# Staging the weights of a two-layer attention tower in late-used buffers, and starting the first gathers among the weight loads

## The chip, the cores and the metric

One NeuronCore of a Trainium2 chip. The metric is device time in microseconds (us) of one execution. The engines are TensorE (PE; its weight loads are PEld), VectorE (DVE), ScalarE (ACT), GpSimd (POOL) and SyncE (SP, which here only issues DMAs). Each engine works through its own instruction stream in order; the streams meet at semaphores.

## The reference, cut to what matters

```python
h = weight[token_ids]                                  # 128 sequences x 128 tokens, 256 wide, float32
h = h + attention(layernorm(h), Wq, bq, Wk, bk, Wv, bv, Wo, bo)      # 16 heads of 64, causal band of 64
h = h + ffn(layernorm(h), Wq2, Wk2, Wv2, Wo2, Wff)     # 16 heads of 16, two l2 norms, gelu
```

Attention adds a bias to q, k and v, and `bo` to its output. The second layer multiplies its attention output by `Wo2`, normalizes, multiplies by `Wff`, normalizes again and applies gelu.

## The kernel before, in words

The 128 sequences come in 32 groups of four (512 tokens). A software pipeline spreads the work of one group over four iterations of eight steps: a table `AT` (line 46) says at which step, counted from the group's own iteration, each kind of work falls. The Python loop `iterations` (line 277) writes out iterations -1 to 33 for every engine, so there is no loop on the chip. Iteration -1 holds only the front of group 0: its token indices and four gathers of table rows (step 0, lines 303 to 307 on SP and 395 to 402 on POOL), the layer norm (step 1 `first_norm`, line 656, and lines 403 to 411; step 2 `normed`, line 527), the transposes `xT` (step 3), and three products of each of steps 4 to 7, one each for k, q and v (k0, q0, v0 in step 4, up to k3, q3, v3 in step 7). A product is six matmuls of 512 columns; ACT then takes the float16 high part out of PSUM (`taken`, line 475) and DVE the low part (`rest`, line 596). Iteration 0 begins with `for_max` of group 0 (line 821), the first scores.

The products share four PSUM banks, `RG`. A table `BANK`, worked out in Python for the steady state, gives each product its bank, and `job` (line 757) waits until DVE has finished with what was on that bank before. In iteration -1, k1 takes the bank of q0, k2 that of q1, q2 that of k2, k3 that of q2, and q3 that of v2.

Every matrix is held as a float16 high part and a float16 low part. So ahead of the pipeline stands a set-up. SP loads nine weights and four biases (lines 286 to 297), all counted on one semaphore `w_in`, into tiles that serve later as q, k and oT buffers of the first groups. ACT waits for all 13 loads (line 461), then writes the high parts; DVE writes the low parts (lines 573 to 590); PE transposes `Wo2` (line 736), multiplies it by `Wff` (line 741), multiplies the bias `bv` by `Wo` in 16 small matmuls (line 744), and spreads `bv Wo + bo` over all partitions (line 747), from where DVE copies it to `c_all` (line 589). POOL builds masks and identities (lines 339 to 368) and then waits on `w_bias` (line 455), which `c_all` completes, before it enters iteration -1. PE's `pe.wait_ge(w_bias, 5)` (line 748) is the same.

On POOL, `res1` (line 453) adds `c_all` to the rows of a second gather, four times for each group. Two waits of one engine in a row are separated by a `sem_inc` on a semaphore that nobody reads (`pool_past` on POOL).

Of the kernel before, what the change touches and what calls it, by code (L numbers as in the profile page):

```python
# [8 lines left out]
ALU = mybir.AluOpType  # L9
# [10 lines left out]
def tower_kernel(nc, tok, table, wq, bq, wk, bk, wv, bv, wo, bo, wq2, wk2, wv2, wo2, wff, out):  # L20
    P = 128
# [84 lines left out]
    with ctx:  # L106
# [100 lines left out]
        w_in = sem("w_in")  # L207
        w_split = sem("w_split")
        w_tmp = sem("w_tmp")
        w_ps = sem("w_ps")  # L210
        w_bias = sem("w_bias")
# [73 lines left out]
        def _(sp):  # L285
            for i, w in enumerate((wq, wk, wv)):
                sp.dma_start(st_w1[i], w.rearrange("(c p) n -> p c n", p=P)).then_inc(w_in, 16)
            sp.dma_start(st_wo, wo.rearrange("(c p) n -> p c n", p=P)).then_inc(w_in, 16)
            for i, w in enumerate((wq2, wk2, wv2)):
                sp.dma_start(st_w2[i], w.rearrange("(c p) n -> p c n", p=P)).then_inc(w_in, 16)  # L290
            sp.dma_start(st_wo2, wo2.rearrange("(c p) n -> p c n", p=P)).then_inc(w_in, 16)
            sp.dma_start(st_wff, wff.rearrange("(c p) n -> p c n", p=P)).then_inc(w_in, 16)
            with nc.allow_non_contiguous_dma(reason="biases, once"):
                for i, b in enumerate((bq, bk)):
                    sp.dma_start(bias_qk[:, i, :], b.rearrange("(c p) -> p c", p=P)).then_inc(w_in, 16)
                sp.dma_start(bv_col[:], bv.rearrange("(c p) -> p c", p=P)).then_inc(w_in, 16)
            sp.dma_start(bo_row[:], bo.rearrange("(a n) -> a n", a=1)).then_inc(w_in, 16)
# [40 lines left out]
        def _(pool):  # L338
# [24 lines left out]
            nc.gpsimd.memset(ones_row[:], 1.0).then_inc(consts, 1)  # L363
            nc.gpsimd.memset(v2n[:], 0.0).then_inc(consts, 1)
            nc.gpsimd.memset(v_lo[:, :, :, HD:VW], 0.0).then_inc(consts, 1)
            nc.gpsimd.memset(v_hi[:, :, :, HD:HD + 1], 1.0).then_inc(consts, 1)
            nc.gpsimd.memset(v_hi[:, :, :, HD + 1:VW], 0.0).then_inc(consts, 1)
            nc.gpsimd.memset(qk2[:], 0.0).then_inc(qk2_zero, 1)

            def iteration(it, live):  # L370
                for s in range(STEPS):
# [23 lines left out]
                    if s == 0 and -1 in live:  # L395
# [64 lines left out]
        def _(act):  # L460
            act.wait_ge(w_in, 16 * 13)
            for i in range(3):
                nc.scalar.activation(w1_hi[:, i], st_w1[i], ACT.Copy, scale=WS).then_inc(w_tmp, 1)
            nc.scalar.activation(wo_hi[:], st_wo, ACT.Copy, scale=WS).then_inc(w_tmp, 1)
            for i in range(3):
                nc.scalar.activation(w2_hi[:, i], st_w2[i], ACT.Copy, scale=WS).then_inc(w_tmp, 1)
            nc.scalar.activation(wf_hi[:, :, 0:D], st_wo2, ACT.Copy, scale=WS).then_inc(w_tmp, 1)
            nc.scalar.activation(bias_qk[:], bias_qk[:], ACT.Copy, scale=WS).then_inc(w_bias, 1)
            act.wait_ge(w_ps, 3)
            for c in range(DC):  # L470
                nc.scalar.activation(st_wf[:, c], RG[:, c, 0:D], ACT.Copy).then_inc(w_bias, 1)
            act.wait_ge(w_bias, 3)
            nc.scalar.activation(wf_hi[:, :, D:2 * D], st_wf, ACT.Copy, scale=WS).then_inc(w_tmp, 1)

            def taken(it, kind, d, n):
# [58 lines left out]
            def iteration(it, live):  # L534
                for s in range(STEPS):
# [28 lines left out]
                    if s == 2 and -1 in live:  # L564
                        normed(it, -1, 2)
                        normed(it, -1, 3)

            iterations(nc.scalar, iteration)


        @block.vector
        def _(dve):
            for n, (lo, st, hi) in enumerate(
                    [(w1_lo[:, i], st_w1[i], w1_hi[:, i]) for i in range(3)] + [(wo_lo[:], st_wo, wo_hi[:])]
                    + [(w2_lo[:, i], st_w2[i], w2_hi[:, i]) for i in range(3)]
                    + [(wf_lo[:, :, 0:D], st_wo2, wf_hi[:, :, 0:D])]):
                dve.wait_ge(w_tmp, n + 1)
                nc.vector.scalar_tensor_tensor(out=lo, in0=st, scalar=WS, in1=hi, op0=ALU.mult,
                                               op1=ALU.subtract).then_inc(w_split, 1)
            dve.wait_ge(w_ps, 1)  # L580
            for c in range(DC):
                nc.vector.tensor_copy(wo2T[:, c], AB[:, c, 0:D]).then_inc(w_split, 1)
            dve.wait_ge(w_tmp, 9)
            nc.vector.scalar_tensor_tensor(out=wf_lo[:, :, D:2 * D], in0=st_wf, scalar=WS, in1=wf_hi[:, :, D:2 * D],
                                           op0=ALU.mult, op1=ALU.subtract).then_inc(w_split, 7)
            dve.wait_ge(w_ps, 4)
# [354 lines left out]
```

## Time and profile before

| | |
|---|---|
| median of 3 runs | 3055.16 us (3054.36 to 3055.97) |
| the profiled execution's own time | 3054.31 us |
| its span, first to last instruction | 3052.6 us |
| mean granted TensorE clock | 0.990 of 2.4 GHz |
| instructions | 90439 |

The span is what the trace covers; the execution's own time holds 1.7 us more, around it. An instruction's row gives its start and duration in us (ns where marked); L400 is line 400 of the kernel. "SPq" is SP's issue of a DMA, not the transfer. In brackets stands how long the engine was idle before, and what released it.

### The profile page before, as it was taken

The numbers are of one execution on the slowest core, as the hardware profiler recorded it, in microseconds if no ns is written. First come the engines' busy times: TensorE is split into PE (matmuls) and PEld (weight loads), VectorE is DVE, ScalarE is ACT, GpSimd is POOL, SyncE is SP. The second block draws the span as 40 slices with busy tenths as digits, with TensorE's granted clock in tenths as the row PEclk, the third lists the DMA queues.
The fourth block names the chain that finished last, engine by engine and source line by source line (L and its number), as shares of the span: only waits on it lengthen the run. The fifth ranks groups of instructions, "written<-read, shape, count | busy, mean of one in ns | idle before, by whom it ended". The sixth has DMA issues, their size and how long they took to land. (4 is left out here: it accounts for less than half of the span.)

```text
span 3052.6 us, 90439 instructions
## 1 busy us (share of the span) xinstructions
PE 2912.2 (95%) x37582; PEld 1873.7 (61%) x37582; DVE 2325.7 (76%) x3949; ACT 1816.6 (60%) x3340; POOL 1945.0 (64%) x2105
## 2 busy tenths in 40 slices
PE   3999999999999999999999999999999999999985
PEld 1566666666666666666666666666666666666652
DVE  2677877778878778877778778777877777777774
ACT  2456656666656666656666655666655666655654
POOL 2666666666666666666666666666666666666661
PEclk8999999999999999999999999999999999999997
DMA  2022122222122222122221122222212222222212
GB/s 86 9 47 52 33 54 50 50 50 50 36 50 50 50 50 50 38 49 50 50 50 50 36 50 50 52 48 50 42 45 50 57 45 48 43 43 50 50 43 49
DMA packets 315992, 145.68 MB, mean 48 GB/s; under 512 B 283841, under 2 KB 302530, under 8 KB 315586
## 3 DMA queue, kind: packets, MB, share of 16 engines
q1 hardware_dynamic: 303298, 106.34, 16.3%
q0 software_dynamic: 12288, 33.57, 3.8%
q8 instruction: 299, 4.90, 0.6%
q14 instruction: 107, 0.88, 0.1%
HBM read 39.20 MB, written 16.78 MB: 18 GB/s over the span
## 5 line engine op out<-in xcount | busy, mean ns | idle before, releaser
L391 POOL TENSOR_TENSOR e_lo<-e_f,e_hi 128x1024 f16<-128x1024 f32 x256 | 545.4, 2130 | 22.0
L559 ACT ACTIVATE e_f<-scores 128x1024 f32<-128x1024 f32 x256 | 262.9, 1027 | 283.8 <-PE scores L843 269.9
L490 ACT ACTIVATE q_hi<-ring,bias_qk 128x512 f16<-128x512 f32 x256 | 176.1, 688 | 387.8 <-PE ring L727 387.8
L727 PE MATMUL ring<-xT_hi,w_hi 128*128 128x512 f16 x1024 | 389.6, 380 | 4.1 <-DVE k_lo L615 1.6
L727 PE MATMUL ring<-xT_lo,w_hi 128*128 128x512 f16 x1024 | 389.6, 380 | 0.0
L727 PE MATMUL ring<-xT_hi,w_lo 128*128 128x512 f16 x1024 | 389.6, 380 | 0.0
L377 POOL TENSOR_SCALAR_AFFINE_SELECT e_f<-e_f 128x1024 f32<-128x1024 f32 x256 | 282.0, 1102 | 159.3 <-ACT e_f L559 158.7
L615 DVE SCALAR_TENSOR_TENSOR q_lo<-ring,bias_qk,q_hi 128x512 f16<-128x512 f32 x256 | 191.9, 750 | 160.9 <-ACT q_hi L490 158.6
L708 DVE TENSOR_REDUCE neg_max<-scores 128x8 bf16<-128x1024 f32 x256 | 312.5, 1221 | 2.6 <-PE scores L871 1.9
L671 DVE TENSOR_REDUCE sum<-f 128x8 f32<-128x1024 f32 x256 | 309.5, 1209 | 4.8 <-ACT f L524 4.8
L693 DVE TENSOR_REDUCE neg_max<-scores 128x8 bf16<-128x1024 f32 x256 | 310.8, 1214 | 0.5 <-PE scores L835 0.5
L388 POOL CAST e_hi<-e_f 128x1024 f16<-128x1024 f32 x256 | 265.5, 1037 | 50.4 <-POOL e_f L382 50.4
L727 PE MATMUL ring<-wo_hi,oT_hi 128*128 128x256 f16 x1024 | 279.1, 273 | 0.9 <-DVE oT_lo L625 0.9
L727 PE MATMUL ring<-wo_hi,oT_lo 128*128 128x256 f16 x1024 | 279.1, 273 | 0.0
L727 PE MATMUL ring<-wo_lo,oT_hi 128*128 128x256 f16 x1024 | 279.1, 273 | 0.0
L414 POOL TENSOR_TENSOR rstd<-rstd,pow_half 128x1 f32<-128x1 f32 x128 | 72.1, 563 | 321.7 <-DVE rstd L653 321.7
L524 ACT ACTIVATE f<-scores 128x1024 f32<-128x1024 f32 x256 | 263.1, 1028 | 10.7 <-issue 5.4
L490 ACT ACTIVATE k_hi<-ring,bias_qk 128x512 f16<-128x512 f32 x256 | 176.0, 687 | 141.3 <-PE ring L727 141.3
L615 DVE SCALAR_TENSOR_TENSOR k_lo<-ring,bias_qk,k_hi 128x512 f16<-128x512 f32 x256 | 192.2, 751 | 88.0 <-ACT k_hi L490 87.7
L620 DVE TENSOR_TENSOR v_lo<-ring,v_hi 128x512 f16<-128x512 f32 x256 | 177.0, 692 | 103.1 <-ACT v_hi L493 103.1
L727 PE MATMUL ring<-v_hi,e_hi 128*128 128x66 f16 x2048 | 216.2, 195 | 32.8 <-issue 32.6
L493 ACT ACTIVATE v_hi<-ring 128x512 f16<-128x512 f32 x256 | 152.9, 597 | 155.8 <-PE ring L727 155.8
(149 smaller groups left out, 8560.7 us busy)
## 6 DMA issues: line engine op xcount, KB each, us to landing
h<-h SPq DMA_DIRECT2D x32, 512.0 KB, 3.5
out_dram<-y SPq DMA_DIRECT2D x32, 512.0 KB, 2.8
rows<-in_L_tok_weight_dram,idx POOLq DMA_INDIRECT x128
res<-in_L_tok_weight_dram,idx POOLq DMA_INDIRECT x128, 2.8
qk2T<-qk SPq DMA_TRANSPOSE x128, 4.3
q_hi<-in_L_attn_Wq_dram SPq DMA_DIRECT2D x1, 1024.0 KB
q_lo<-in_L_attn_Wk_dram SPq DMA_DIRECT2D x1, 1024.0 KB
k_hi<-in_L_attn_Wv_dram SPq DMA_DIRECT2D x1, 1024.0 KB
```

The source lines that it names most:

```text
L377: nc.gpsimd.affine_select(out=ef, in_=ef, compare_op=ALU.is_ge, fill=0.0, base=0, pattern=[[0, 2 * C4], [1, P]], channel_multiplier=-1).th ...
L388: nc.gpsimd.tensor_copy(e_hi[:, w % 2].rearrange("p b c n -> p (b c n)"), e_f[:, w % 2].rearrange("p b c n -> p (b c n)")).then_inc(e_h, 1)
L391: nc.gpsimd.tensor_tensor(e_lo[:, w % 2].rearrange("p b c n -> p (b c n)"), e_f[:, w % 2].rearrange("p b c n -> p (b c n)"), e_hi[:, w % 2 ...
L490: nc.scalar.activation(hi[:, n], b, ACT.Identity, bias=bias_qk[:, w, n:n + 1]).then_inc(high[kind], 1)
L524: nc.scalar.activation(f[:, t % 2, c].rearrange("p (b m) n -> p b (m n)", b=2), EF[:], ACT.Exp, scale=SCALE2).then_inc(f_exp, 2)
L559: nc.scalar.activation(e_f[:, w % 2].rearrange("p b c n -> p b (c n)"), AB[:], ACT.Exp, scale=SCALE1).then_inc(e_exp, 1)
L615: nc.vector.scalar_tensor_tensor(out=lo[:, n], in0=b, scalar=bias_qk[:, w, n:n + 1], in1=hi[:, n], op0=ALU.add, op1=ALU.subtract).then_inc ...
L620: nc.vector.tensor_tensor(v_lo[:, t, hs, 0:HD], b.rearrange("p (h d) -> p h d", d=HD), v_hi[:, t, hs, 0:HD], ALU.subtract).then_inc(done[k ...
L671: nc.vector.tensor_reduce(out=sum2[:, t % 2, c * 8:(c + 1) * 8], in_=f[:, t % 2, c], op=ALU.add, axis=AX.X).then_inc(f_sum, 1)
L693: nc.vector.tensor_reduce(out=neg_max[:, w % 2], in_=AB[:].rearrange("p b (c n) -> p b c n", c=C4), op=ALU.max, axis=AX.X, negate=True).th ...
L708: nc.vector.tensor_reduce(out=neg_max2[:, v % 2], in_=EF[:].rearrange("p b (c n) -> p b c n", c=4), op=ALU.max, axis=AX.X, negate=True).th ...
L727: ins = MM(dst, x, w, start=n == 0, stop=n == 3 * len(a) - 1, skip_group_check=True)
```

## The change

The weights are loaded into other tiles, which the pipeline reaches later: `Wq` and `Wk` into `f`, `Wv` into `e_f`, `Wo` into `qk2T`, the rest into `y`, `z2`, `h3` and `square`. Each load, or each group of loads that are used together, has a semaphore of its own. SP first issues the indices of group 0, then the loads in the order Wk, Wq, Wo2, Wff, Wv, bq, bk, Wo, bv, bo and the three of the second layer. POOL issues the four gathers as soon as the masks and identities are built, and its other constants come after them. The set-up work is cut into pieces `highs`, `lows` and `setup`: piece 0 stands ahead of iteration -1, the others at the ends of its steps (ACT: `Wo` after step 4, the three second-layer weights after 5, `Wo2` and `Wo2 Wff` after 6; DVE: `Wv` in step 1, `Wo` after 4, `c_row` and the second-layer weights after 6, `c_all` and the last after 7; PE: `bv Wo` after step 5, the spread of `c_row` after 7). Every first use waits for its own piece. `for_max` and `res1` wait for `c_ok`; in `res1` this wait, and a `sem_inc` ahead of it, are issued every time.

```diff
-        st_w1 = [flat32(x[:], "p c n -> p (c n)").rearrange("p (c n) -> p c n", c=DC) for x in (q_hi, q_lo, k_hi)]
-        st_wo = flat32(k_lo[:], "p c n -> p (c n)").rearrange("p (c n) -> p c n", c=HC)
...
+        early = f[:].rearrange("p t c m n -> p (t c m n)")
+        st_w1 = [x.rearrange("p (c n) -> p c n", c=DC) for x in
+                 (early[:, 0:2048], early[:, 2048:4096], e_f[:].rearrange("p w b c n -> p (w b c n)"))]
...
         def _(sp):
-            for i, w in enumerate((wq, wk, wv)):
-                sp.dma_start(st_w1[i], w.rearrange("(c p) n -> p c n", p=P)).then_inc(w_in, 16)
...
-            sp.wait_ge(qk2_zero, 1)
+            def load_weights():
+                def w_rows(w):
+                    return w.rearrange("(c p) n -> p c n", p=P)
+
+                for i, w in ((1, wk), (0, wq)):
+                    sp.dma_start(st_w1[i], w_rows(w)).then_inc(w1_in[i], 16)
+                sp.dma_start(st_wo2, w_rows(wo2)).then_inc(wo2_in, 16)
+                sp.dma_start(st_wff, w_rows(wff)).then_inc(wff_in, 16)
+                sp.dma_start(st_w1[2], w_rows(wv)).then_inc(w1_in[2], 16)
+                with nc.allow_non_contiguous_dma(reason="biases, once"):
+                    for i, b in enumerate((bq, bk)):
+                        sp.dma_start(bias_qk[:, i, :], b.rearrange("(c p) -> p c", p=P)).then_inc(bqk_in, 16)
+                    sp.dma_start(st_wo, w_rows(wo)).then_inc(wo_in, 16)
+                    sp.dma_start(bv_col[:], bv.rearrange("(c p) -> p c", p=P)).then_inc(bv_in, 16)
+                sp.dma_start(bo_row[:], bo.rearrange("(a n) -> a n", a=1)).then_inc(bo_in, 16)
+                for i, w in enumerate((wq2, wk2, wv2)):
+                    sp.dma_start(st_w2[i], w_rows(w)).then_inc(w2_in, 16)
+                sp.wait_ge(qk2_zero, 1)
...
                         sp.dma_start(idx[:], tok[:, bass.ds(it * T + T, T)]).then_inc(idx_in, 16)
+                        if it == -1:
+                            load_weights()
...
             nc.gpsimd.memset(pow_half[:], -0.5).then_inc(consts, 1)
-            nc.gpsimd.memset(ones_row[:], 1.0).then_inc(consts, 1)
...
-            nc.gpsimd.memset(qk2[:], 0.0).then_inc(qk2_zero, 1)
+            pool.wait_ge(consts, 2)
+
+            def other_constants():
+                nc.gpsimd.memset(ones_row[:], 1.0).then_inc(consts, 1)
...
+                nc.gpsimd.memset(qk2[:], 0.0).then_inc(qk2_zero, 1)
...
                                 in_offset=bass.IndirectOffsetOnAxis(ap=idx[:, t:t + 1], axis=0)).then_inc(gathered, 16)
+                        if it == -1:
+                            other_constants()
...
                         pool.wait_ge(gathered2, count(it, 16 * T, d, 16 * T))
+                        pool.sem_inc(pool_past, 1)
+                        pool.wait_ge(c_ok, 1)
                         nc.gpsimd.tensor_tensor(res1[:, t], res1[:, t], c_all[:], ALU.add).then_inc(res1_ok, 1)
 
-            pool.wait_ge(w_bias, 5)
...
         def _(act):
-            act.wait_ge(w_in, 16 * 13)
...
+            def highs(n):
+
+                if n == 0:
+                    for i in (1, 0):
+                        act.wait_ge(w1_in[i], 16)
+                        nc.scalar.activation(w1_hi[:, i], st_w1[i], ACT.Copy, scale=WS).then_inc(w1_high, 1)
+                    act.wait_ge(wo2T_ps, 1)
+                    nc.scalar.activation(wo2T, AB[:, :, 0:D], ACT.Copy).then_inc(wo2T_ok, 1)
+                    act.wait_ge(w1_in[2], 16)
+                    nc.scalar.activation(w1_hi[:, 2], st_w1[2], ACT.Copy, scale=WS).then_inc(w1_high, 1)
+                    act.wait_ge(bqk_in, 32)
+                    nc.scalar.activation(bias_qk[:], bias_qk[:], ACT.Copy, scale=WS).then_inc(bqk_ok, 1)
+                elif n == 1:
+                    act.wait_ge(wo_in, 16)
+                    nc.scalar.activation(wo_hi[:], st_wo, ACT.Copy, scale=WS).then_inc(wo_high, 1)
...
+                    if it == -1 and s in (4, 5, 6):
+                        highs(s - 3)
+
+            highs(0)
             iterations(nc.scalar, iteration)
...
         def _(dve):
...
+            def lows(n):
+
+                if n == 0:
+                    for j, i in enumerate((1, 0)):
+                        dve.wait_ge(w1_high, j + 1)
+                        low(w1_lo[:, i], st_w1[i], w1_hi[:, i]).then_inc(w1_ok, 1)
+                elif n == 1:
+                    dve.wait_ge(w1_high, 3)
+                    low(w1_lo[:, 2], st_w1[2], w1_hi[:, 2]).then_inc(w1_ok, 1)
...
+                    if it == -1 and s == 1:
+                        lows(1)
+                    if it == -1 and s in (4, 6, 7):
+                        lows({4: 2, 6: 3, 7: 4}[s])
+
+            lows(0)
             iterations(nc.vector, iteration)
...
-            pe.wait_ge(consts, 7)
-            pe.wait_ge(cstep, 13)
-            pe.wait_ge(w_in, 16 * 13)
...
-            pe.wait_ge(w_bias, 5)
+            def setup(n):
+
+                if n == 0:
+                    pe.wait_ge(cstep, 3)
+                    pe.wait_ge(wo2_in, 16)
...
+                elif n == 1:
+                    pe.wait_ge(wo_in, 16)
+                    pe.wait_ge(bv_in, 16)
+                    for c in range(HC):
+                        ins = MM(AB[0:1, 0, 0:D], bv_col[:, c:c + 1], st_wo[:, c], start=c == 0, stop=c == HC - 1)
+                    ins.then_inc(c_ps, 1)
+                else:
+                    pe.wait_ge(c_row_ok, 1)
...
+                    if n == 0 and it - d == 0:
+                        pe.wait_ge(w1_ok, 1 if kind == "k" else 2)
...
+                if w == 0 and it - d == 0:
+                    pe.wait_ge(c_ok, 1)
...
+                    if it == -1 and s in (5, 7):
+                        setup((s - 3) // 2)
+
+            setup(0)
             iterations(nc.tensor, iteration)
```

## Rows read from the trace of the kernel before

**Rows 1.** The page: busy time, share of the span and instructions.

```profile
PE 2912.2 (95%) x37582; PEld 1873.7 (61%) x37582; DVE 2325.7 (76%) x3949; ACT 1816.6 (60%) x3340; POOL 1945.0 (64%) x2105
```

**Rows 2.** Waits of the whole span: engine, line, releaser; us in total, times, longest.

```profile
POOL rows L400 <- DVE c_all L589: 35.0, 1, 35.0
ACT w_hi L463 <- DMA rows<-in_L_attn_bo_dram: 16.9, 1, 16.9
```

**Rows 3.** Timeline, first 60 us: start, us, engine and line, what, idle before.

```profile
0.80 0.45 SPq L287 DMA_DIRECT2D q_hi<-in_L_attn_Wq_dram  x1
...
3.22 4.03 SPq L290 DMA_DIRECT2D oT_hi<-in_L_ffn_Wq_dram  x1
...
5.22 0.10 POOL L362 MEMSET pow_half<- 128x4 f32 x1
...
6.68 2.14 POOL L368 MEMSET qk<- 128x2080 f16 x1
...
42.45 0.42 DVE L589 COPY c_all<-scores 128x256 f32<-128x256 f32 x1 [0.85 <-PE scores L747]
43.87 1.23 POOL L400 DMA_INDIRECT rows<-in_L_tok_weight_dram,idx  x1 [35.05 <-DVE c_all L589]
...
47.90 0.95 POOL L400 DMA_INDIRECT rows<-in_L_tok_weight_dram,idx  x1 [0.30 <-issue]
50.79 1.41 DVE L660 BATCH_NORM_STATS2 st<-rows 128x6 f32<-128x256 f32 x4 [7.91 <-DMA rows<-in_L_tok_weight_dram,idx]
...
55.18 2.07 ACT L531 ACTIVATE xn<-rows,shift,rstd 128x256 f32<-128x256 f32 x4 [17.07 <-POOL shift L409]
```

**Rows 4.** SP's index loads (L307) and their time from issue to landing.

```profile
DMA to landing us min/median/max: 1.5/3.3/4.4
```

**Rows 5.** Windows: stretch, length, engines' busy us, PEclk, DMA share, GB/s (last).

```profile
7.00:12.00 5.00, 0.00 (x0) 0.00 (x0) 0.00 (x0) 0.00 (x0) 1.82 (x2) 1.00 1.03 403
12.00:16.60 4.60, 0.00 (x0) 0.00 (x0) 0.00 (x0) 0.00 (x0) 0.00 (x0) 1.00 1.10 365
16.60:19.00 2.40, 0.00 (x0) 0.00 (x0) 0.00 (x0) 0.00 (x0) 0.00 (x0) 1.00 0.70 7
...
48.00:49.00 1.00, 0.00 (x0) 0.00 (x0) 0.00 (x0) 0.00 (x0) 0.85 (x1) 0.50 0.44 131
...
65.60:65.80 0.20, 0.20 (x2) 0.03 (x1) 0.00 (x0) 0.20 (x1) 0.00 (x0) 0.64 0.00 0
```

**Rows 6.** Lines by form, 17 to 60 us: count, busy us, mean ns, idle before.

```profile
L578 DVE SCALAR_TENSOR_TENSOR w_lo<-q_lo,w_hi 128x2048 f16<-128x2048 f32 x1 | 2.3, 2284 | 0.0
...
L463 ACT ACTIVATE w_hi<-k_hi 128x2048 f16<-128x2048 f32 x1 | 1.9, 1893 | 0.0
...
L578 DVE SCALAR_TENSOR_TENSOR w_lo<-oT_hi,w_hi 128x512 f16<-128x512 f32 x3 | 1.9, 682 | 0.0
```

**Rows 7.** Timeline, 38 to 84 us: the bias products, k0, k2, q2, first scores.

```profile
38.35 2.29 PEld L744 LDWEIGHTS scores<-k_lo,bv_col 128*1 128x1 f32 x11 [0.30 <-issue]
...
59.84 0.61 PE L727 MATMUL ring<-xT_hi,w_hi 128*128 128x512 f16 x1 [1.41 <-DVE xT_lo L605]
...
71.03 0.39 PE L727 MATMUL ring<-xT_hi,w_hi 128*128 128x512 f16 x1 [0.27 <-DVE q_lo L615]
...
74.07 0.39 PE L727 MATMUL ring<-xT_hi,w_hi 128*128 128x512 f16 x1 [1.57 <-DVE k_lo L615]
...
81.43 0.39 PE L830 MATMUL scores<-ident_h,band 64*128 64x256 bf16 x4 [0.27 <-DVE q_lo L615]
```

**Rows 8.** Transposes of set-up (L736), then of all groups (L766): ns min/median/max.

```profile
L736 PE MATMUL scores<-ident,oT_hi x4: 421/421/445, 19.1 to 19.8; 128*128 128x128 f32 x4
L766 PE MATMUL ring<-ident,xn x256: 272/273/475, 56.4 to 2826.0; 128*128 128x128 f32 x128
```

**Rows 9.** The chain that ended last: issue gaps on POOL, behind L421 and L422.

```profile
3041.13 0.14 issue
...
3041.51 0.07 issue
```

More of the change, by code:

```diff
@@ L204, in tower_kernel @@
         RG = ctx.enter_context(nc.psum_tensor("ring", [P, 4, 512], F32))
[L207 to L211, printed above, removed]
+        w1_in = [sem(f"w1_in{i}") for i in range(3)]
+        wo_in = sem("wo_in")
+        w2_in = sem("w2_in")
+        wo2_in = sem("wo2_in")
+        wff_in = sem("wff_in")
+        bqk_in = sem("bqk_in")
+        bv_in = sem("bv_in")
+        bo_in = sem("bo_in")
+        w1_high = sem("w1_high")
+        w1_ok = sem("w1_ok")
+        wo_high = sem("wo_high")
+        wo_ok = sem("wo_ok")
+        w2_high = sem("w2_high")
+        w2_ok = sem("w2_ok")
+        wf_high = sem("wf_high")
+        wf_ok = sem("wf_ok")
+        wo2T_ps = sem("wo2T_ps")
+        wo2T_ok = sem("wo2T_ok")
+        wf_ps = sem("wf_ps")
+        wf_f = sem("wf_f")
+        bqk_ok = sem("bqk_ok")
+        c_ps = sem("c_ps")
+        c_row_ok = sem("c_row_ok")
+        c_ps2 = sem("c_ps2")
+        c_ok = sem("c_ok")
         consts = sem("consts")
@@ L460, in _ @@
         def _(act):
-            act.wait_ge(w_in, 16 * 13)
[L462 to L473, printed above, removed]
+            def highs(n):
[12 more added lines that the diff above has]
+                    nc.scalar.activation(wo_hi[:], st_wo, ACT.Copy, scale=WS).then_inc(wo_high, 1)
+                elif n == 2:
+                    act.wait_ge(w2_in, 48)
+                    for i in range(3):
+                        nc.scalar.activation(w2_hi[:, i], st_w2[i], ACT.Copy, scale=WS).then_inc(w2_high, 1)
+                else:
+                    nc.scalar.activation(wf_hi[:, :, 0:D], st_wo2, ACT.Copy, scale=WS).then_inc(wf_high, 1)
+                    act.wait_ge(wf_ps, 1)
+                    nc.scalar.activation(st_wf[:], EF[:, :, 0:D], ACT.Copy).then_inc(wf_f, 1)
+                    act.wait_ge(wf_f, 1)
+                    nc.scalar.activation(wf_hi[:, :, D:2 * D], st_wf[:], ACT.Copy, scale=WS).then_inc(wf_high, 1)
@@ L572, in _ @@
         def _(dve):
[L573 to L586, printed above, removed]
-            nc.vector.tensor_tensor(c_row[:], EF[0:1, 0, 0:D], bo_row[:], ALU.add).then_inc(w_split, 1)
@@ L588, in _, with low @@
-            dve.wait_ge(w_ps, 5)
-            nc.vector.tensor_copy(c_all[:], EF[:, 1, 0:D]).then_inc(w_bias, 2)
-            dve.wait_ge(consts, 7)
+            def low(lo, st, hi):
+                return nc.vector.scalar_tensor_tensor(out=lo, in0=st, scalar=WS, in1=hi, op0=ALU.mult, op1=ALU.subtract)
+            def lows(n):
[6 more added lines that the diff above has]
+                    low(w1_lo[:, 2], st_w1[2], w1_hi[:, 2]).then_inc(w1_ok, 1)
+                elif n == 2:
+                    dve.wait_ge(wo_high, 1)
+                    low(wo_lo[:], st_wo, wo_hi[:]).then_inc(wo_ok, 1)
+                elif n == 3:
+                    dve.wait_ge(c_ps, 1)
+                    dve.wait_ge(bo_in, 16)
+                    nc.vector.tensor_tensor(c_row[:], AB[0:1, 0, 0:D], bo_row[:], ALU.add).then_inc(c_row_ok, 1)
+                    for i in range(3):
+                        dve.wait_ge(w2_high, i + 1)
+                        low(w2_lo[:, i], st_w2[i], w2_hi[:, i]).then_inc(w2_ok, 1)
+                else:
+                    dve.wait_ge(c_ps2, 1)
+                    nc.vector.tensor_copy(c_all[:], AB[:, 1, 0:D]).then_inc(c_ok, 1)
+                    dve.wait_ge(wf_high, 1)
+                    low(wf_lo[:, :, 0:D], st_wo2, wf_hi[:, :, 0:D]).then_inc(wf_ok, 1)
+                    dve.wait_ge(wf_high, 2)
+                    low(wf_lo[:, :, D:2 * D], st_wf[:], wf_hi[:, :, D:2 * D]).then_inc(wf_ok, 1)
+                    dve.wait_ge(consts, 7)
@@ L773, in job @@
                     e, t = n // T, n % T
+                    if n == 0 and it - d == 0:
+                        pe.wait_ge(w1_ok, 3)
                     x = [[z[:, (it - d) % 2, i, t * P:(t + 1) * P] for z in (xT_hi, xT_lo)] for i in range(DC)]
@@ L816, in job @@
                     pe.wait_ge(done["z"], count(it, T, d, n + 1))
+                    if n == 0 and it - d == 0:
+                        pe.wait_ge(wf_ok, 2)
                     ins = product(b, [(zT_hi[:, c], zT_lo[:, c]) for c in range(DC)],
```

63 lines of the change are left out of this document (30 added, 33 removed).

## The prediction

> **What bounds the kernel now.** The page comes first: PE is busy for 95% of the span [rows 1], so in the steady state nothing beside PE matters, and this change takes no matmul out of it. What is left is the time in which PE cannot work yet. The waits of the whole span, longest first, show two single ones: POOL stood idle 35.0 us before its first gather, until DVE had copied `c_all`, and ACT 16.9 us until the last of 13 loads was in [rows 2]. The timeline of the first 60 us puts them in a row: loads from 0.80, `c_all` done at 42.87 (42.45 + 0.42), first gather at 43.87, fourth ended at 48.85, first layer norm at 50.79, its scaling `xn` at 55.18 [rows 3], first product k0 at 59.84 [rows 7]. So 59.84 us pass before the first product, and from the norm on the chain is 50.79 to 59.84, 9.05 us. Gathers and norm use no weight: about 37 us of the head is waiting that the data does not ask for.
>
> **The gathers.** POOL's constants up to `pow_half` end at 5.32 [rows 3]. The indices are now the first DMA, issued at about 0.80 as the first load was; even the slowest index load of the trace, 4.4 us [rows 4], would land them at 5.2. Before, 1.00 us passed from the release to the first gather, so it starts at 6.3. Four gathers took 43.87 to 48.85, 4.98 us, and the norm began 1.94 later: 11.3 and 13.2 if nothing disturbs them. That is one end: k0 at 13.2 + 9.05 = 22.3.
>
> What disturbs them is the loads, which fill the DMA engines from 7 to 16.6 us, at 403 and then 365 GB/s, and the biases up to 19.0 [rows 5]. Gathers alone moved 131 GB/s [rows 5]. No row shows the two together. If rows of both alternate, one of 16 engines moves 403/16 = 25 KB/us; a gather has 8 rows of 1 KB on it, each behind one weight row of 4 KB: 8 x 5/25 = 1.6 us instead of the 1.25 of their issue, 1.4 us over four. While Wo2 and Wff pass, their rows are 1 KB and this falls away, so I take 1.2: norm at 14.4, **k0 at 23.5**. The other end is that the gathers come behind all loads: 19.0, and 0.52 MB at 403 GB/s more, 1.3, make 20.3 and k0 at about 29.5. I take the near end because the engines were not behind with a gather in any row, and half the traffic then has small rows.
>
> **The weights must be there by then.** ACT writes the high parts of Wk, Wq and Wv, copies `Wo2` transposed and scales the bias before it comes to `xn`, which with k0 at 23.5 is due at 23.5 - 4.66 = 18.8 (4.66 from 55.18 to 59.84). The loads had moved 3.7 MB from 7.0 to 16.6 us out of 5.5, so 1.8 MB by 7.0 [rows 5]. In the new order Wk and Wq (2.1 MB) are in by 7.7, Wv (3.7 MB) by 11.7 and, with the gathers' 1.3 between, 13.0; two biases at 2.4/3 = 0.8 each follow [rows 5]; with 1 us to land, 15.6. SP's queue may stall at the biases, as it did for 4.03 us once [rows 3]; 3.2 us of margin remain. A high part of Wv is 1.9 us [rows 6], so ACT is free at about 16. On DVE the norm stands behind the low parts of Wk and Wq (2.3 each [rows 6]): Wq landed at 8.7, high part to 10.6, low part to 12.9, before 14.4. Wv's low part falls into the 5 us in which DVE waited for `xT_hi`. POOL's other constants take 3.5 us (5.32 to 8.82 [rows 3]) after the gathers, to 14.8, and the norm needs POOL only at 16.6. All this is hidden.
>
> **What comes back in iteration -1.** (a) Behind v1, PE multiplies `bv` by `Wo` in 16 matmuls. Their weight loads followed each other by 2.29/10 = 0.22 us at full clock [rows 7], so 3.6 us. Before, PE waited there 0.27 us for q1's bank ahead of k2 [rows 7]; 3.3 us are on the path. Under them lie ACT's and DVE's parts for Wo (1.9 and 2.3): k1 and q1 leave the ring later, but at k0 + 13.3, before PE is done at k0 + 14.4. (b) DVE's `c_row` and three low parts (0.4 + 1.9 [rows 6]) stand between v2 and k3, and the first scores now wait for the copy `c_all`, behind v3's low part. In the time from k0: v2 off DVE at 21.7, low parts to 24.0, k3, q3, v3 to 26.2 (0.75, 0.75, 0.69), copy to 26.6. Without (b) the scores would come at 21.6 + 3.3 = 24.9 (21.6 is 81.43 - 59.84 [rows 7]): 1.7 us more. Together **5.0 us**; at least 3, if DVE's parts slip into PE's waits (such as the 1.57 us before q2 [rows 7]), at most 9, if the bias products still run at half clock.
>
> **PE's clock.** The window column reads 1.00 for the whole beginning, but the transposes of the set-up took 421 ns at 19 us, against 272 in the rest [rows 8]: they ran at 1.2 GHz, and the column shows nothing before its first change. It was also at 0.50 from k0 until 65.7 [rows 5]: 14 matmuls at 0.43 us and not 0.22, which costs 2.9 us. PE's new work before k0, four transposes and `Wo2 Wff`, ends some us before `xT`, and PE is idle again between; I leave the cost as it is.
>
> **POOL's new wait** in `res1`, with a `sem_inc` ahead of it, comes 128 times. At the end of the span the gap ahead of an instruction was 0.14 us behind the `sem_inc` of line 421 and 0.07 behind the plain wait of line 424 [rows 9]; with 0.02 for the `sem_inc` itself 0.09 more, x 128 = 11.5 us of POOL, which is idle for a third of the span [rows 1]. I take 0; that idle time hides it.
>
> **The sum.** 59.84 - 23.5 = 36.3 saved, 5.0 returned: 31.3 us less. From the profiled execution's 3054.31 that is 3023.0; the median of the runs stands 0.85 higher, so **3023.9 us**.
>
> **The rivals.**
> - *The gathers come behind the loads*, and the queues do not alternate row by row. For it: the loads are 1.8 MB deep in the engines when the first gather comes. Against it stands only that no row shows a gather held up. k0 at up to 29.5, 6 us later: 3030. Chance 0.14. The Trainium skill (DMA: Bandwidth & Descriptors, "Queues, rings and completion order") says that an engine takes turns among its queues by packets, typically 9 to 17 rows each. By that an estimate from the page would be 1.4 to 2.7 us for each gather's turn, k0 at 23 to 28, and 3024 to 3029; no run here shows the turns.
> - *The clock is already full at k0*, because PE worked shortly before: 2.9 us less, 3021. The 421 ns row speaks against it. Chance 0.07.
> - *POOL's wait reaches the path*: 0.09 us x 128 gives back 11.5 us, 3035.5. It is against POOL's idle third. Chance 0.04.
> - *No change*: the same wait at 0.20 to 0.29 us each returns 25 to 37 us. Chance 0.02.
> - *Slower*: the same place, when each wait holds POOL's masks of the next step up so far that PE waits for them; it decides from (31.3 + 6.1)/128 = 0.29 us each, and at 0.35 gives 13.5 us more, 3069. No gap on POOL's chain is that long. Chance 0.03.
>
> **How the numbers follow.** The forecast keeps 0.70. The range begins at 3017: gathers undisturbed (-1.2), 3 us returned instead of 5.0, clock full (-2.9), and 0.8 in `xT`, with transposes of 272 ns and not 421. It ends at 3033: gathers last (+6) and 3 us more returned. Left out are the three cases of POOL's wait, 0.09, and what exceeds these sums. A measurement of this kernel can tell about 0.2%, 6.1 us, from no change; faster by more has 0.70 + 0.14 + 0.07 + 0.04 = 0.95, within 0.02, slower 0.03.
>
> **What would show it.** First gather near 6.3 us and norm near 14.4 (at 20 the first rival holds); `xn` released by POOL's shift and not by a load; k0 near 23.5 at half clock; first scores 26.6 us behind k0, released by the copy of `c_all`; from there to the end the same length as before, with `res1` late for nobody. The prediction is wrong if ACT waits for a bias after 19 us, or if the steady state's length changes.

## The result, and the profile after

The changed kernel takes 3031.05 us (median of 4 runs, 3028.70 to 3033.14) beside 3055.51 for the kernel before on the same chip: ratio 0.992, 95% interval 0.9905 to 0.9934. That is 24.5 us less; the forecast was 3023.9, 31.3 less, in a range of 3017 to 3033. The profiled execution is the longest of the four, 3033.14 us, with a span of 3031.4.

First the timeline of the changed kernel, to be held against [rows 3] and [rows 7]. L429 is the gather, L623 a low part on DVE, L437 POOL's pow, L793 a product, L817 the bias products, L918 the first scores.

```profile
6.32 1.23 POOL L429 DMA_INDIRECT rows<-in_L_tok_weight_dram,idx  x1 [1.00 <-POOL pow_half L388]
...
8.34 2.29 DVE L623 SCALAR_TENSOR_TENSOR w_lo<-f,w_hi 128x2048 f16<-128x2048 f32 x1 [8.34 <-ACT w_hi L498]
...
9.11 2.35 POOL L429 DMA_INDIRECT rows<-in_L_tok_weight_dram,idx  x1 [0.30 <-issue]
...
10.95 2.29 DVE L623 SCALAR_TENSOR_TENSOR w_lo<-f,w_hi 128x2048 f16<-128x2048 f32 x1 [0.32 <-ACT w_hi L498]
...
11.76 2.30 POOL L429 DMA_INDIRECT rows<-in_L_tok_weight_dram,idx  x1 [0.31 <-issue]
...
16.28 0.20 ACT L504 ACTIVATE bias_qk<-bias_qk 128x16 f32<-128x16 f32 x1
...
19.32 1.40 DVE L721 BATCH_NORM_STATS2 st<-rows 128x6 f32<-128x256 f32 x4 [6.08 <-DMA rows<-in_L_tok_weight_dram,idx]
...
21.36 2.28 DVE L623 SCALAR_TENSOR_TENSOR w_lo<-e_f,w_hi 128x2048 f16<-128x2048 f32 x1
21.54 3.02 POOL L437 TENSOR_TENSOR rstd<-rstd,pow_half 128x4 f32<-128x4 f32 x1 [3.90 <-DVE rstd L727]
...
25.68 2.07 ACT L577 ACTIVATE xn<-rows,shift,rstd 128x256 f32<-128x256 f32 x4 [9.20 <-POOL shift L440]
...
30.34 0.61 PE L793 MATMUL ring<-xT_hi,w_hi 128*128 128x512 f16 x1 [1.42 <-DVE xT_lo L666]
...
40.63 3.61 PE L817 MATMUL scores<-qk2T,bv_col 128*1 128x256 f32 x16
...
44.18 0.39 PE L793 MATMUL ring<-xT_hi,w_hi 128*128 128x512 f16 x1
...
55.58 0.41 DVE L646 COPY c_all<-scores 128x256 f32<-128x256 f32 x1
...
56.14 0.39 PE L918 MATMUL scores<-ident_h,band 64*128 64x256 bf16 x4 [1.21 <-DVE c_all L646]
```

The first gather starts where it was forecast, at 6.32. Then three things are later than forecast. The third and fourth gather take 2.35 and 2.30 us, where a gather takes 0.95; both begin while DVE is at a low part, and end 0.8 after that part ends. From the end of the fourth, 14.06, to the norm pass 5.26 us (1.94 before). And the pow takes 3.02 us, beside a low part of DVE that began 0.18 earlier. So k0 starts at 30.34, 29.5 us earlier than before, and 36.3 were expected.

The windows of the changed kernel (columns as in [rows 5]) show the loads from the ninth to the 22nd us:

```profile
9.00:10.00 1.00, 0.14 (x1) 0.18 (x2) 1.00 (x1) 0.99 (x1) 0.90 (x1) 1.00 1.13 394
...
13.00:14.00 1.00, 1.00 (x4) 0.75 (x3) 0.24 (x1) 0.00 (x0) 1.00 (x1) 1.00 1.56 113
...
18.00:19.00 1.00, 0.00 (x0) 0.00 (x0) 0.00 (x0) 0.00 (x0) 0.00 (x0) 1.00 1.06 172
...
20.00:21.00 1.00, 0.00 (x0) 0.00 (x0) 0.85 (x5) 0.00 (x0) 0.00 (x0) 1.00 0.93 294
21.00:22.00 1.00, 0.00 (x0) 0.00 (x0) 0.96 (x6) 0.00 (x0) 0.46 (x1) 1.00 0.07 6
```

The DMA engines have work all the time (share 0.7 to 1.6) until about 21. The rows have landed at 19.3. `Wo`, issued at 8.94 ahead of the fourth gather's end, took 9.8 us to land, so it was in at 18.8; the second layer's weights came later. So the gathers neither came through alone nor behind all loads.

From k0 to the first scores pass 25.80 us, 21.59 before; the scores wait for `c_all`, as forecast. They come 25.3 us earlier than before. What follows them takes 2975.3 us of the span here, 2971.2 before; where these 4 us lie is told under run 12.

### The profile page after: what moved, and what is told of

Its sections match the earlier page's. It is cut to its first block and busy times, and to the rows that moved or that the text cites. A ratio compares the mean times of both kernels' runs of the same rounds, so it can differ in the third digit from the quotient of the medians.

```text
span 3031.4 us, 90571 instructions
## 1 busy us (share of the span) xinstructions
PE 2914.2 (96%) x37582; PEld 1875.0 (62%) x37582; DVE 2324.0 (77%) x3947; ACT 1817.2 (60%) x3340; POOL 1950.0 (64%) x2105
## 5 line engine op out<-in xcount | busy, mean ns | idle before, releaser
L793 PE MATMUL ring<-xT_hi,w_hi 128*128 128x512 f16 x1024 | 389.5, 380 | 3.6 <-DVE k_lo L676 1.6
L793 PE MATMUL ring<-xT_hi,w_lo 128*128 128x512 f16 x1024 | 389.4, 380 | 0.0
L793 PE MATMUL ring<-xT_lo,w_hi 128*128 128x512 f16 x1024 | 389.4, 380 | 0.0
L793 PE MATMUL ring<-wo_hi,oT_hi 128*128 128x256 f16 x1024 | 279.6, 273 | 0.8 <-DVE oT_lo L686 0.8
L793 PE MATMUL ring<-wo_lo,oT_hi 128*128 128x256 f16 x1024 | 279.5, 273 | 0.0
L793 PE MATMUL ring<-wo_hi,oT_lo 128*128 128x256 f16 x1024 | 279.5, 273 | 0.0
L793 PE MATMUL ring<-v_hi,e_hi 128*128 128x66 f16 x2048 | 216.6, 195 | 34.0 <-issue 33.8
```

Source lines behind the costliest of these rows:

```text
L793: ins = MM(dst, x, w, start=n == 0, stop=n == 3 * len(a) - 1, skip_group_check=True)
```

## The experiments

Each run is held against the kernel before, measured beside it on the same chip; that kernel's median was 3053.32 for the first four, 3053.78 for the next four, 3054.80 for the last four. Positions come from the timeline of each run.

**1. POOL's pow without a low part beside it.** On DVE:

```diff
                 elif n == 1:
+                    dve.wait_ge(ln1_sh, 1)
                     dve.wait_ge(w1_high, 3)
```

> Wv's low part on DVE waits until POOL has made the shift. Theory, held POOL: an instruction of DVE with two inputs in SBUF keeps POOL's pow waiting (3.02 us against 1.05 before), so pow takes 1.05 again, norm to first product k0 falls from 11.0 to 9.05, k0 from 30.3 to about 28.4, and the time by 2.0 us. Rival, POOL's own: the first pow behind the memsets is slow by itself; it stays at 3.0 and k0 at 30.3.

Timeline of this run:

```profile
21.59 1.05 POOL L437 TENSOR_TENSOR rstd<-rstd,pow_half 128x4 f32<-128x4 f32 x1 [3.90 <-DVE rstd L728]
23.75 2.29 DVE L623 SCALAR_TENSOR_TENSOR w_lo<-e_f,w_hi 128x2048 f16<-128x2048 f32 x1 [2.25 <-POOL shift L440]
...
28.41 0.61 PE L794 MATMUL ring<-xT_hi,w_hi 128*128 128x512 f16 x1 [1.42 <-DVE xT_lo L667]
```

The pow takes 1.05 and k0 starts at 28.41, 1.93 earlier. 3027.2 us, ratio 0.9912 (0.9895 to 0.9928). It was the low part that held the pow, not that it was POOL's first pow.

**2. The gathers without a low part beside them.**

```diff
                 if n == 0:
+                    dve.wait_ge(consts, 3)
                     for j, i in enumerate((1, 0)):
```

(`consts` reaches 3 with the memset that POOL does behind the gathers.)

> DVE's low parts of Wk and Wq wait until POOL has issued the four gathers. Theory, held POOL: the third and fourth gather take 0.95 and not 2.35 and 2.30, the fourth ends at 11.3 and not 14.1; the norm, 19.3 after the change, comes at 16.5 if landing hangs on the issue, and near 18 if it hangs on the loads' traffic. k0 follows by the same amount (27.5 to 29). Rival, full DMA queues: the gathers wait for the transfer engines; they still take 2.3 us and nothing moves.

Timeline, POOL and DVE:

```profile
9.08 0.95 POOL L429 DMA_INDIRECT rows<-in_L_tok_weight_dram,idx  x1 [0.31 <-issue]
...
10.33 0.95 POOL L429 DMA_INDIRECT rows<-in_L_tok_weight_dram,idx  x1 [0.30 <-issue]
...
11.50 4.50 DVE L623 SCALAR_TENSOR_TENSOR w_lo<-f,w_hi 128x2048 f16<-128x2048 f32 x2 [11.50 <-POOL ones_row L392]
...
12.71 2.15 POOL L397 MEMSET qk<- 128x2080 f16 x1
...
15.91 1.40 DVE L722 BATCH_NORM_STATS2 st<-rows 128x6 f32<-128x256 f32 x4
...
18.12 3.02 POOL L437 TENSOR_TENSOR rstd<-rstd,pow_half 128x4 f32<-128x4 f32 x1 [3.27 <-DVE rstd L728]
```

The third and fourth gather are back at 0.95, under the same loads: the theory holds, the rival falls. The fourth ends at 11.28, the norm follows straight behind the low parts at 15.91 (the rows had landed before), and k0 starts at 26.91. The pow is held again, since its low part stayed. POOL's memsets, which read nothing, keep their 2.15 us beside DVE's low parts (2.14 before [rows 3]). 3024.44 us, 0.9904 (0.9888 to 0.9921).

**3. The later loads behind the gathers.** On SP:

```diff
+                    sp.wait_ge(gathered, 16 * T)
                     sp.dma_start(st_wo, w_rows(wo)).then_inc(wo_in, 16)
```

> Wo, bv, bo and the three weights of the second layer are issued only when the gathers have landed. Theory, shared transfer: the 5.3 us from the fourth gather's end (14.1) to the norm (1.9 before) are made by Wo's megabyte beside them; the norm comes at 16 to 17, k0 at about 27.5, 3 us saved, since Wo is needed only 7 us behind k0. Rival, the backlog ahead (Wv and the biases, issued before): the norm stays at about 19 and k0 at 30.

Timeline:

```profile
11.82 2.37 POOL L430 DMA_INDIRECT rows<-in_L_tok_weight_dram,idx  x1 [0.31 <-issue]
...
15.99 1.40 DVE L722 BATCH_NORM_STATS2 st<-rows 128x6 f32<-128x256 f32 x4 [2.62 <-DMA rows<-in_L_tok_weight_dram,idx]
...
27.00 0.61 PE L794 MATMUL ring<-xT_hi,w_hi 128*128 128x512 f16 x1 [1.41 <-DVE xT_lo L667]
```

From the fourth gather's end, 14.19, to the norm now pass 1.80 us, about the 1.94 of the kernel before, where no load ran beside them. At 14.19 Wv and the two biases were nearly in (by issue and time to landing, at 14.5 to 15.1), so Wo's megabyte, with the small loads behind it, made the delay. k0 starts at 27.00, and nobody waits for Wo later. 3026.32 us, 0.9914 (0.9898 to 0.9931).

**4. The repeated wait in `res1`.**

```diff
+                        if t == 0 and it - d == 0:
+                            pool.sem_inc(pool_past, 1)
+                            pool.wait_ge(c_ok, 1)
-                        pool.sem_inc(pool_past, 1)
-                        pool.wait_ge(c_ok, 1)
```

> The wait for c_ok in res1, with its sem_inc, is issued for the first group's first tile alone, not 128 times. Forecast: POOL's idle time hides it, so the stretch from the first scores to the end keeps its length and the time stays within 2 us of the changed kernel's. Rival of the prediction, POOL's wait on the path: 11.5 us less.

3028.55 us, ratio 0.9919 (0.9903 to 0.9936): 24.8 less than before, as the changed kernel (24.5). The 11.5 us are not there; the wait is hidden. (Its stretch behind the first scores is 2971.7 and not 2975.3; run 12 comes to that.)

**5. The bias products ahead of iteration -1.**

```diff
-                    if it == -1 and s in (5, 7):
-                        setup((s - 3) // 2)
+                    if it == -1 and s == 7:
+                        setup(2)
             setup(0)
+            setup(1)
```

> PE multiplies bv by Wo right behind Wo2 Wff, ahead of iteration -1, and no longer behind v1. In the changed kernel PE is idle from 15.4 to 26.8, Wo and bv land by 19.5, and 16 matmuls at half clock take 6.9 us. Theory, as the prediction had it: the products cost 3.3 us on the path behind v1; the first scores come 22.5 us behind k0 (25.8 after the change), k0 keeps its 30.3, the time falls by 3.3; if the clock is then full at k0, by up to 2 us more. Rival: ACT's and DVE's parts of Wo and of the second layer, which lay under the products, now set the pace; no more than 1 us is gained.

Timeline, PE:

```profile
19.67 6.10 PE L817 MATMUL scores<-qk2T,bv_col 128*1 128x256 f32 x16 [4.13 <-DMA bv_col<-in_L_attn_bv_dram]
...
29.80 0.39 PE L793 MATMUL ring<-xT_hi,w_hi 128*128 128x512 f16 x1 [1.42 <-DVE xT_lo L666]
...
51.96 0.40 PE L918 MATMUL scores<-ident_h,band 64*128 64x256 bf16 x4 [1.21 <-DVE c_all L646]
```

The scores come 22.16 us behind k0, 3.64 less, and k0 itself at 29.80. But k0's matmul takes 0.39 us here and 0.61 in the other runs: PE worked until 25.8, and the clock was at 2.4 GHz at k0. That is worth 2.0 of the 3.64 (see below), so taking the products away gives back 1.6 and not 3.3; the rest of their place is taken by DVE's low part of Wo, behind which k1 and q1 leave the ring (PE waits 1.80 for q1 ahead of k2 here, 0.27 in the kernel before). Half of the theory, half of the rival. 3026.63 us, 0.9908 (0.9891 to 0.9924).

**6. `c_all` early.** On DVE `c_row` moves behind v1, the copy behind v2, the low parts of `wf` to step 1 of iteration 0; on PE:

```diff
-                    if it == -1 and s in (5, 7):
-                        setup((s - 3) // 2)
+                    if it == -1 and s in (5, 6):
+                        setup(s - 4)
```

> DVE makes c_row behind v1, PE spreads it behind v2, DVE copies c_all behind v2, and the last two low parts (Wo2 and Wo2 Wff) move to iteration 0. Theory, as the prediction had it: the copy and what stands beside it keep the first scores waiting; they come 24.4 us behind k0 and not 25.8, the time falls by 1.4. Rival: the low parts of the second layer between v2 and k3 hold DVE anyway; at most 0.3 us.

The scores come 24.46 behind k0, 1.34 less, as expected. The time does not follow: 3031.11 us, 0.9928 (0.9911 to 0.9944), 22.7 less than before. Runs 8 and 9 show where a part of it went.

**7. The gathers behind the loads.** On POOL:

```diff
                         ge(pool, xn_ok, count(it, T, -1, 0))
+                        if it == -1:
+                            pool.wait_ge(w2_in, 48)
```

> POOL waits for the last weights of the second layer before the gathers; all else as after the change. Theory: the gathers among the loads are worth what the loads' end costs: first gather at about 21.7, norm at 28.6, k0 at 39.6, 9 us later than 30.3, so 20 us of the 29.5 that k0 won come from the splits that moved behind it and 9 from the gathers. Rival: under the loads' traffic the gathers won almost nothing; k0 at 33 or less.

Timeline:

```profile
21.73 1.23 POOL L431 DMA_INDIRECT rows<-in_L_tok_weight_dram,idx  x1 [16.42 <-issue]
...
28.50 1.41 DVE L723 BATCH_NORM_STATS2 st<-rows 128x6 f32<-128x256 f32 x4 [15.30 <-DMA rows<-in_L_tok_weight_dram,idx]
...
39.52 0.61 PE L795 MATMUL ring<-xT_hi,w_hi 128*128 128x512 f16 x1 [1.42 <-DVE xT_lo L668]
```

To a tenth as expected. Of the 29.5 us at k0, 9.2 come from the gathers among the loads and 20.3 from the set-up work that no longer stands ahead of them. 3042.12 us, 0.996 (0.9946 to 0.9974).

**8 and 9. Together.** In both, DVE's low part of Wk waits for the gathers as in run 2, that of Wq for the shift, that of Wv comes behind xT, and Wo waits as in run 3. Run 8 (e8) has run 6's `c_all` too, run 9 (e9) has not.

```diff
                 if n == 0:
-                    for j, i in enumerate((1, 0)):
-                        dve.wait_ge(w1_high, j + 1)
-                        low(w1_lo[:, i], st_w1[i], w1_hi[:, i]).then_inc(w1_ok, 1)
+                    dve.wait_ge(consts, 3)
+                    dve.wait_ge(w1_high, 1)
+                    low(w1_lo[:, 1], st_w1[1], w1_hi[:, 1]).then_inc(w1_ok, 1)
+                elif n == 6:
+                    dve.wait_ge(ln1_sh, 1)
+                    dve.wait_ge(w1_high, 2)
+                    low(w1_lo[:, 0], st_w1[0], w1_hi[:, 0]).then_inc(w1_ok, 1)
...
-                    if it == -1 and s == 1:
-                        lows(1)
+                    if it == -1 and s in (1, 3):
+                        lows(6 if s == 1 else 1)
```

> Together: DVE's low part of Wk behind the four gathers, that of Wq behind POOL's shift, that of Wv behind xT; Wo and what follows it loaded behind the gathers; c_row and c_all early as in e6. Theory, held POOL and shared transfer: gathers end at 11.3, norm at 14 to 16, pow 1.05, k0 at 23 to 25, the prediction's 23.5; first scores 24.4 behind it; 8 us less than the changed kernel, 32 less than the kernel before. Rival: Wv and the biases ahead of the gathers keep them to 18 or later; k0 at 27 and 5 us less than the changed kernel.

> As the run with everything together (e8), but with c_row, c_all and the last low parts where the change has them: k0 at 24.7 again, first scores 25.8 behind it, 5.6 us less than the changed kernel. If moving two low parts into iteration 0 cost there what it won before, this is as fast as e8 or faster; if not, 1 us slower.

Norm 15.67 and 15.87, pow 1.05 in both, k0 24.71 and 24.92, first scores 49.80 and 50.27. 3025.24 us (0.9903, 0.9886 to 0.9919) and 3024.17 us (0.9898, 0.9883 to 0.9913): 28.5 and 30.6 less than their kernel before. The theory holds for k0; for the time, run 9 won 5.8 us on the changed kernel, 5.6 were expected, and run 8 only 4 of 8. Twice now the earlier `c_all` gained at the first scores and not at the end. The timelines show where it went. The scores of the second group, in run 8 and then in run 9:

```profile
116.83 0.39 PE L927 MATMUL scores<-ident_h,band 64*128 64x256 bf16 x4
```

```profile
116.09 0.39 PE L923 MATMUL scores<-ident_h,band 64*128 64x256 bf16 x4
```

Run 8 was 0.47 ahead at the first scores and is 0.74 behind here. Between the two lies iteration 0, in which the runs differ only by the two low parts that run 8 has moved there: they cost 1.2 us in their new place. The medians differ by 2.1, more than the 0.74, but the two intervals overlap.

The norm also tells about the loads. Run 9, DVE:

```profile
15.87 1.41 DVE L726 BATCH_NORM_STATS2 st<-rows 128x6 f32<-128x256 f32 x4 [2.06 <-DMA rows<-in_L_tok_weight_dram,idx]
```

Its fourth gather ends at 11.29, so the landing takes 4.58 with Wo kept back, while Wv and the biases are still on their way.

**10. Wv behind the gathers too.** As run 9, with Wv's load behind the same wait on SP, and ACT's high part of it behind xT.

```diff
-                sp.dma_start(st_w1[2], w_rows(wv)).then_inc(w1_in[2], 16)
...
                     sp.wait_ge(gathered, 16 * T)
+                    sp.dma_start(st_w1[2], w_rows(wv)).then_inc(w1_in[2], 16)
```

> As e9, with Wv too loaded behind the gathers (ACT's and DVE's parts of it behind xT). Theory, shared transfer: the fourth gather's end to the norm was 1.9 alone, 4.4 with Wv and the biases beside it and 5.3 with Wo too; with the biases alone 2.5 to 3.2, norm at 14 to 14.5, k0 at 23 to 23.5, another 1.3 us. Rival: the biases' 2048 small rows hold the gathers; the norm stays at 15.7.

Timeline:

```profile
10.32 0.94 POOL L430 DMA_INDIRECT rows<-in_L_tok_weight_dram,idx  x1 [0.30 <-issue]
...
13.20 0.37 SPq L318 DMA_DIRECT2D e_f<-in_L_attn_Wv_dram  x1
...
13.69 1.40 DVE L729 BATCH_NORM_STATS2 st<-rows 128x6 f32<-128x256 f32 x4
...
15.91 1.05 POOL L438 TENSOR_TENSOR rstd<-rstd,pow_half 128x4 f32<-128x4 f32 x1 [1.08 <-DVE rstd L735]
...
22.73 0.61 PE L801 MATMUL ring<-xT_hi,w_hi 128*128 128x512 f16 x1 [1.41 <-DVE xT_lo L674]
...
49.10 0.39 PE L926 MATMUL scores<-ident_h,band 64*128 64x256 bf16 x4 [1.21 <-DVE c_all L654]
```

SP, which waits for the gathers, issues Wv at 13.20: the rows landed by then, 1.94 us after the last gather's end, as without any load beside them. k0 starts at 22.73, a little ahead of the 23 to 23.5 expected. **3019.90 us, ratio 0.9891 (0.9876 to 0.9906)**: 34.9 less than the kernel before and, with run 12 on the same chip, 10.1 less than the changed kernel. It beats both. But in the profiled executions only 6.75 us of that are there at the first scores (49.10 and 55.85); the rest arises behind them, where no edit is. Against run 9 it is the same: 1.3 were expected, 4.3 measured, and 1.17 are there at the first scores (k0 is 2.19 earlier, but the clock rises 5.3 us behind it and not 3.1).

**11. The bias products in iteration 0.** As run 10, with the products, `c_row` and `c_all` on the second score tile, in steps 1 to 4 of iteration 0.

```diff
-                    if it == -1 and s in (5, 7):
-                        setup((s - 3) // 2)
+                    if it == 0 and s in (1, 3):
+                        setup((s + 1) // 2)
```

> As e10, with the bias products, c_row and c_all in iteration 0 on the second score tile, so that nothing of them lies ahead of the first scores: these come 21 to 22.5 behind k0 and not 25.8. Theory: iteration 0 has idle PE time that takes half of the products; 1.5 to 3 us less than e10. Rival: PE sets the pace there too, and the products cost the same 3.6 us a little later; no gain in time.

First scores at 45.11, 22.38 behind k0 and 4.0 earlier than in run 10. 3021.63 us, 0.989 (0.9875 to 0.9905), and so no gain: the rival's outcome. Its span behind the first scores is 2974.8, run 10's 2969.0. The second group's scores come at 113.99, in run 10 at 114.91: of the 4.0 us 3.1 are given back within iteration 0, by the products and what goes with them. That difference then stays the same up to the 28th group's scores, 2431 us behind the first ones in the kernel before; the other 2.7 of the 5.8 us arise behind that, where the clock fell near 2545 us and not in run 10.

**12. The changed kernel once more.**

> The changed kernel once more, beside the versions below on one chip: k0 at 30.3 and first scores at 56 again. If the 4 us by which its profiled run was longer behind the first scores (2975.3, against 2971.2 before and 2971.6 without the repeated wait) were the clock's spells at the end of the span and no part of the change, this run comes back to 2971 to 2973 or to another number that its half-clock spells account for; if they belong to the change, 2975 again.

k0 at 30.44, first scores at 55.85, 2974.8 us behind them; 3029.99 us, 0.9919 (0.9905 to 0.9932). So the 4 us behind the first scores were no accident of one execution. Windows from the first scores to the last group's first norm, and from there to the end of PE's work, for the kernel before (first two rows) show how long each stretch is and its granted clock (third column from the right):

```profile
81.43:2806.30 2724.87, 2683.68 (x34978) 1734.41 (x34978) 2140.37 (x3648) 1665.54 (x3061) 1808.59 (x1934) 1.00 0.21 47
2806.30:3040.70 234.40, 197.34 (x2501) 125.50 (x2497) 160.40 (x267) 124.58 (x243) 113.51 (x125) 0.94 0.20 45
```

and for the changed kernel:

```profile
56.14:2782.30 2726.16, 2685.01 (x34980) 1735.14 (x34981) 2141.11 (x3650) 1665.04 (x3060) 1808.81 (x1934) 1.00 0.21 47
2782.30:3019.60 237.30, 199.70 (x2498) 126.44 (x2494) 159.60 (x267) 124.90 (x243) 113.48 (x125) 0.93 0.20 44
```

1.3 us are lost in the middle and 2.9 in the last 240 us, where PE has gaps and the clock falls now and then. In the middle too there are short spells at 1.2 GHz. PE stands idle for 2.6 us at two places of the work there, about 1217 and 2494 us behind the first scores, in the kernel before, in the changed one and in run 10 alike; the profile shows nothing that it waited for. The first of them in the changed kernel, then in run 10:

```profile
1275.49 0.19 PE L793 MATMUL ring<-v_hi,e_hi 128*128 128x66 f16 x1 [2.64 <-issue]
```

```profile
1267.96 0.19 PE L801 MATMUL ring<-v_hi,e_hi 128*128 128x66 f16 x1 [2.61 <-issue]
```

At these places the clock falls in some executions and not in others. Before the change it fell at the first (near 1301 us) and not at the second; after the change at both (near 1277 and 2553); in run 10 at neither. The second place before (first row) and after the change:

```profile
2565.29:2590.29 25.00, 22.39 (x304) 14.26 (x298) 17.42 (x29) 13.36 (x25) 17.60 (x16) 1.00 0.36 86
```

```profile
2540.00:2565.00 25.00, 22.39 (x261) 13.89 (x252) 16.22 (x26) 13.01 (x24) 17.61 (x16) 0.93 0.37 86
```

Run 10's stretch behind the first scores is the shortest of these, 2969.0. No instruction there was changed, and why the same idle time is followed by a fall in one run and not in another is open.

A rival for the 4 us is the repeated wait in `res1`, since run 4, without it, has 2971.7. Marks in between speak against it. The 28th group's scores come 2431.7 us behind the first ones before and after the change, and 2431.4 in run 4, with 27 of the 32 groups begun; 1.2 us are added by the next group's, where the spell near 2553 lies, and 2.9 behind the last group's. And runs 2, 3, 7 and 10, which have the wait, take 2969.0 to 2971.8. That the clock's spells make up all of the 4 us was not tested.

## Why the prediction was right, and where not

**What bounds the kernel, and the gathers' place:** right. The first gather was forecast at 6.3 and started at 6.32, k0 follows from the norm, and run 7 puts 9.2 us on the gathers and 20.3 on the set-up work.

**"All this is hidden":** the step that failed. The prediction laid DVE's low parts beside POOL's gathers and pow and asked only whether each would be done in time. They held POOL: 2.76 us at the gathers (14.06 against the 11.3 forecast; run 2 gives 11.28) and 1.97 at the pow (run 1: k0 1.93 earlier). The Trainium skill (SBUF — State Buffer, "Who interferes with whom") states the rule that was needed: a VectorE instruction with two inputs in SBUF gets in the way of a GpSimd instruction that reads SBUF, not of one that only writes it, and whichever starts second waits. The trace agrees on the first two points: a low part reads the weight and its high part from SBUF; gather and pow, which read, ended 0.8 and 0.9 us after the low part that had begun before them; the memsets were not held. For the gathers the same section differs: it gives, as inferred, a reason why a `tensor_tensor` does not stall a DMA that GpSimd issues, and here DVE's `scalar_tensor_tensor` did (run 2); the measurement decides. On the third point the trace agrees but for one case: a low part that began beside a running gather (8.34, the gather 7.85 to 8.80) took its usual 2.29.

The kernel before had no gather or pow behind such an instruction of DVE, but one of its rows shows the same meeting the other way round. DVE's `v2n` has two inputs in SBUF; POOL's `e_lo` reads two:

```profile
L681 DVE TENSOR_TENSOR v2n<-v,rsum x256: 278/291/1307, 192.7 to 3034.1; 128x128 f32<-128x128 f32 x128
```

(ns, min/median/max; the longest is in the x2 of the next rows)

```profile
2948.09 2.13 POOL L391 TENSOR_TENSOR e_lo<-e_f,e_hi 128x1024 f16<-128x1024 f32 x1
...
2949.06 1.51 DVE L681 TENSOR_TENSOR v2n<-v,rsum 128x128 f32<-128x128 f32 x2
```

One `v2n` of 256 began beside `e_lo`, and it took 1.31 us, until 0.15 after `e_lo`'s end. So the prediction could have asked for the longest duration of each line. The trace also shows what does not hold POOL: 29 gathers and 29 pows began while DVE was at `sum<-f`, which has one input in SBUF, and kept 0.95 and 1.05; and 58 `v2n` began beside a running gather, with neither of the two longer for it.

**The size of the shared transfer:** too small. 1.2 us were taken, with 0 and 7 as ends. From the last gather's end to the norm it was 5.26 where 1.94 + 1.2 were forecast, 2.1 too little. Which load it is depends on when the gathers end: at 14.19 it was Wo (run 3, with Wo kept back: 1.80); at 11.3 Wv too is still coming (run 9, with Wo kept back: 4.58; run 10, with both kept back: 1.94). The three shortfalls are 2.76 + 2.12 + 1.97 = 6.85; from 23.5 to 30.34 it is 6.84.

**The first rival** gave 3030 and k0 at 29.5, and the measured time lies there. Its mechanism is a part of what happened: the rows did land half a microsecond behind Wo, the last large load issued before the fourth gather ended. But loads were still coming until 21; with the same loads and the fourth gather at 11.28 (run 2) the rows were there by 15.91; and two of the three parts, 4.73 of 6.85 us, are not transfers at all.

**The range** was met by luck. Its upper end, 3033, was made of gathers that come last (6 us) and of 3 us more in iteration -1. Neither happened; the two holds, which were not in it, and a landing later than forecast came to nearly the same sum.

**What comes back:** 5.0 forecast, 4.2 measured (25.80 - 21.59). The clock differs between the two: it rose 4.0 us behind k0 here and 5.9 before. Over the runs with iteration -1 as the change has it, the way from k0 to the first scores grows by half of that time: 25.37 (3.1 us, run 4), 25.80 (4.0), 26.03 (4.5, run 1), 26.37 (5.2, run 2). Without the slow part it is 25.80 - 2.0 = 23.8, and before 21.59 - 2.95 = 18.6: 5.2 us, as forecast. Its division was right too: from k0 to k2 (44.18) it is 13.84, 11.19 before, and without the slow part 3.6 more, with 3.3 forecast for part (a); from k2 to the first scores it is 1.6 more (11.96, 10.40 before), with 1.7 forecast for part (b); run 6 takes 1.34 of that back. But a cost on the path is not what its removal gives: without the products (run 5) only 1.6 of the 3.6 come back, because DVE's low part of Wo, which lay under them, then holds the ring at the same place.

**The clock at k0:** right, at half; run 5 shows the rival's case, where PE worked until shortly before. **POOL's wait:** right, nothing (run 4). **The steady state's length** was to stay, and the prediction had named a change of it as a sign of being wrong. It grew by 4 us in the two profiled executions, all of it behind the 28th group's scores, where the clock column differs (run 12); this was not foreseen, and its cause is open. The other sign did not come: ACT scaled the bias at 16.28 without waiting.

## What to carry to other kernels

When work is moved beside other work, ask not only whether it is done in time but whether the two engines can run at once: here DVE's low parts, with two SBUF inputs each, held POOL's gathers and its pow, and one wait that put them one behind the other won more than the overlap. Loads that are needed late are best issued behind small transfers that are needed first; holding back Wv and Wo until the gathers had landed cost nothing that the runs show, since they were still in time. And a gain ahead of a long steady part is read at a mark in the trace (k0, first scores), because the stretch behind it moved by some us (2969.0 to 2975.3) between runs that had not changed it. And work taken off the path gives back only what the work that lay under it leaves free (run 5).

## What was not expected of the hardware

A gather of 0.95 us took 2.35, and a pow of 1.05 took 3.02, beside one DVE instruction of 2.28 us with two SBUF inputs, while a POOL memset beside such instructions kept its 2.15. A gather's landing grew from 1.94 to 5.26 us with a megabyte of 1 KB rows issued beside it. And in the middle of the steady state spells at 1.2 GHz stood at two places where PE had been idle for 2.6 us: before the change at the first place alone, after it at both, in run 10 at neither.
